# The last attention and the router of a two-layer Perceiver block: tile 3 projected unscaled, the residual added in PSUM, the gate logits taken from the un-normalised sum

### What is the reference?

```python
def _ln(x, g, b, eps=1e-05):
    mu = jnp.mean(x, -1, keepdims=True)
    v = jnp.mean((x - mu) ** 2, -1, keepdims=True)
    return (x - mu) * jax.lax.rsqrt(v + eps) * g + b
def _mha(x, w, b, ow, ob):                      # x: (L=2, N=256, D=256), H=4 heads of 64
    qkv = x @ w.T + b
    ...
    scores = jnp.einsum('nhld,nhmd->nhlm', q, k) / np.float32(np.sqrt(HD))
    attn = jax.nn.softmax(scores, axis=-1)      # over m: two keys
    o = jnp.einsum('nhlm,nhmd->nhld', attn, v)...
    return o @ ow.T + ob
def _moe(x, wg, w1, b1, w2, b2):                # 512 rows, E=8 experts, cap=64 rows each
    gates = jax.nn.softmax(xf @ wg, axis=-1)
    idx = jnp.argmax(gates, axis=-1)
    ...                                         # slot of each row at its expert, rows over cap dropped
    h = jnp.einsum('ecd,edf->ecf', disp, w1) + b1[:, None, :]
    y = (jnp.einsum('ecf,efd->ecd', h, w2) + b2[:, None, :]).reshape(E * cap, D)
    ...
y1 = _ln(x + _mha(x, in_proj_w, in_proj_b, out_proj_w, out_proj_b), ln1_g, ln1_b)
y2 = _ln(y1 + _moe(y1, wg, w1, b1, w2, b2), ln2_g, ln2_b)
```

### Which lines change?

Nothing is changed in what is computed; the order of the sums differs.

- **Pair 0 is finished inside the low-rank attention.** New `LAST_AT` and longer generators: the last piece of tile 2's projection is issued two passes earlier, softmax, values, turning and output projection of pair 0 follow earlier, and the residual and mean and variance stand before the last `oT_lo`; the scaling to y1 follows right behind it.
- **Tile 3 is projected unscaled.** DVE only subtracts the mean; the transposes and the projection use that, and the factor 1/sigma (`rstd`) is applied where the projection is read from PSUM (`scalar_tensor_tensor` with `scale`), together with the bias. ACT copies the transposed tile in DVE's place.
- **Dot products of pair 1 in three parts.** Tile 1's query with its own key is done ahead; tile 3's query with tile 1's key goes to POOL; DVE does the two with tile 3's key.
- **Two keys' values in one product.** With shares that sum to one, o = v1 + a3 (v3 - v1): POOL prepares b - v1, DVE adds the scaled projection to get v3 - v1 (`dv`), multiplies once, and adds v1 for each tile apart.
- **The residual is added in PSUM.** PE multiplies x0 by the identity into the bank (`z1`) in which the output projection then accumulates; DVE takes mean and variance from there.
- **The gate logits come from the un-normalised sum.** With y1 = (z - mean) rstd g + b, the logits are ((z (g wg)) - mean sum(g wg)) rstd + b wg. z (g wg) is x0 (g wg) + o (w6o (g wg)). PE turns g, b and w6o, forms the small products, and ACT copies them; DVE puts the logits of tiles 1 and 3 together in four instructions of 8 columns. The y1 of those tiles is written later, between the one-hot places.
- **The gathering** goes by tile rather than by bank: tiles 0 and 2 first, then 1 and 3. `y1` lies in another buffer, the transfers of the last two expert weights wait for `m_o` 3 in place of 2, and fewer fillers are issued: 15, 3, 9, 6, 12, 12 in place of 21, 3, 40, 5, 5, 31, 5, 12, 12.

```diff
-FILL = (21, 3, 40, 0, 31)
+FILL = (15, 3, 9, 0, 6)
...
-    (49, 51, 53, 54, 55, 58, 59, 64, 69, 71,),
-    (40, 48, 57, 66, 70,),
-    (42, 44, 46, 48, 49, 52, 52, 54, 55, 55, 56, 57, 59, 64, 65, 67, 69,),
+    (49, 51, 53, 54, 55, 58, 59, 60, 67, 68,),
+    (38, 49, 56, 64, 66,),
+    (42, 44, 46, 48, 49, 52, 53, 54, 55, 55, 56, 57, 59, 60, 64, 65, 67, 71, 72, 72,),
...
+            def leave_first():
+                pe.wait_ge(s("m_o"), 1)
+                turn_pair(o6, 0, 6, "m_oT_ps", 0)
...
+                pe.wait_ge(s("m_oT"), 1)
...
+                pe.wait_ge(s("m_y1"), 1)
+                turn_pair(x0, 0, 6, "m_yT_ps", 0)
+                for w in range(2):
+                    for c in range(DC):
+                        mm = pe.transpose(ps[:, 5, (2 * w + c) * P:(2 * w + c + 1) * P], (ln1g, ln1b)[w][:, c * P:(c + 1) * P], ident)
+                mm.then_inc(s("g_ps"), 1)
+                pe.wait_ge(s("x_bo"), B + 3)
+                turn_pair(x0, 0, 4, "m_yT_ps", 1)
+                pe.wait_ge(s("m_qkv0"), 7)
+                for n in range(DC):
+                    for c in range(DC):
+                        mm = pe.transpose(ps[:, 0, (n * DC + c) * P:(n * DC + c + 1) * P], w6o[:, c, n * P:(n + 1) * P], ident)
+                mm.then_inc(s("g_ps"), 1)
...
+                for t in (1, 3):
+                    pe.matmul(z1[t], ident, x0[:, t, :], start=True, stop=False)
...
+                mm.then_inc(s("m_logit"), 1)
+                keep_busy(FILL[2], 7)
+                pe.wait_ge(s("g_in"), 5)
+                for b in range(B):
+                    pe.wait_ge(s("m_o"), 2 + b)
+                    for c in range(DC):
+                        mm = pe.transpose(ps[:, 7 - 7 * b, c * P:(c + 1) * P], o6[:, 2 * b + 1, c * P:(c + 1) * P], ident)
+                    mm.then_inc(s("m_oT_ps"), 1)
+                for c in range(DC):
+                    pe.matmul(ps[:, 5, 0:8], gbT[:, 0, c], wgt[:, c], start=(c == 0), stop=False, skip_group_check=True)
+                for c in range(DC):
+                    pe.matmul(ps[:, 5, 8:16], gbT[:, 1, c], wgt[:, c], start=False, stop=False, skip_group_check=True)
+                for c in range(DC):
+                    for n in range(DC):
+                        mm = pe.matmul(ps[:, 5, 16 + 8 * c:24 + 8 * c], w6oT[:, n, c * P:(c + 1) * P], wgn[:, n], start=False,
+                                       stop=(c == DC - 1 and n == DC - 1), skip_group_check=True)
+                mm.then_inc(s("g_ps"), 1)
+                for t in (1, 3):
...
+                    for c in range(DC):
+                        mm = pe.matmul(z1[t], oT6[:, c, t * P:(t + 1) * P], w6o[:, c, :], start=False, stop=(c == DC - 1))
+                    mm.then_inc(s("m_out"), 1)
...
+                pe.wait_ge(s("g_in"), 6)
+                for t in (1, 3):
+                    for k, (aT, w) in enumerate(((x0T, wgn), (oT6, w6og))):
+                        for c in range(DC):
+                            mm = pe.matmul(ps[:, 4, t * E6:(t + 1) * E6], aT[:, c, t * P:(t + 1) * P], w[:, c, :],
+                                           start=(k == 0 and c == 0), stop=(k == 1 and c == DC - 1))
+                mm.then_inc(s("m_logit"), 1)
...
                 pe.wait_ge(s("m_y1_lo"), 2)
...
+                    for t in (1, 3):
+                        dispatch(t, 1, to, cols)
...
+                act.wait_ge(s("g_ps"), 1)
+                for w in range(2):
+                    act.activation(gbT[:, w], bank(5, a=2 * DC)[:, DC * w:DC * (w + 1)], ACT.Copy, scale=(-1.0, 1.0)[w])\
+                        .then_inc(s("g_in"), 1)
+                weights6(1)
+                turned_pair(1, 4)
...
+                for c in range(DC):
+                    act.activation(wgn[:, c], wgt[:, c], ACT.Identity, scale=gbT[:, 0, c, 0:1]).then_inc(s("g_in"), 1)
+                act.wait_ge(s("g_ps"), 2)
+                act.activation(w6oT, bank(0, a=DC), ACT.Copy).then_inc(s("g_in"), 1)
...
+            pool.wait_ge(s("m_qkv0"), 7)
+            pool.tensor_tensor(pairs(1)[:, 1, 0], qkv[:, 3, 0:256], qkv[:, 1, 256:512], ALU.mult).then_inc(s("m_prod"), 1)
...
+                    yield
+                    dve.wait_ge(s("m_out"), 1)
...
+                    link(dve.tensor_tensor(xs, xs, bank(6, a=2), ALU.add))
+                    norm_stats(x0, 0, (0, 2))
+                    yield
+                    first_norm = norm_apply(x0, 0, (0, 2), ln1g, x0, lambda t: ln1b)
+                    next(first_norm)
+                    publish(next(first_norm), "m_y1")
...
-                first_norm = norm_apply(x0, 0, (0, 2), ln1g, x0, lambda t: ln1b)
-                next(first_norm)
...
+                dve.scalar_tensor_tensor(x0[:, 3, :], x0[:, 3, :], scale, b6o, ALU.mult, ALU.add).then_inc(s("x_bo"), 1)
...
-                link(dve.tensor_tensor(qkv[:, 3, :], ps[:, 0:2, :].rearrange("p b n -> p (b n)")[:, 0:768], b6i, ALU.add))
-                link(queries_times_keys(dve, 1))
-                scores6(1)
-                publish(next(first_norm), "m_y1")
...
-                residual(1, 3)
-                second_norm = norm_apply(x0, 1, (1, 3), ln1g, x0, lambda t: ln1b)
-                next(second_norm)
-                publish(next(second_norm), "m_y1")
+                dve.scalar_tensor_tensor(qkv[:, 3, 0:512], ps[:, 0, :], scale, b6i[:, 0:512], ALU.mult, ALU.add).then_inc(s("m_qkv0"), 1)
...
+                link(dve.tensor_tensor(pairs(1)[:, :, 1], qkv[:, 1:NT:2, 0:256], k3, ALU.mult))
+                dve.tensor_reduce(sc[:, 1, :, 1, :], heads(pairs(1)[:, :, 1]), AX.X, ALU.add)
...
+                dve.scalar_tensor_tensor(dv, ps[:, 1, 0:D], scale, dv, ALU.mult, ALU.add)
+                shares6(1)
+                link(by_share(1, 1, dv, o6[:, 1:NT:2, :]))
+                for t in (1, 3):
+                    dve.tensor_tensor(o6[:, t, :], o6[:, t, :], qkv[:, 1, 512:768], ALU.add).then_inc(s("m_o"), 1)
...
+                        add_eps((1, 3))
+                    dve.scalar_tensor_tensor(x0[:, t, :], z, mv4[:, t, 0:1], ln1g, ALU.subtract, ALU.mult)
...
+                for t in (1, 3):
+                    o = dve.scalar_tensor_tensor(u8[:, t, :], g_sum, mv4[:, t, 0:1], ps[:, 4, t * E6:(t + 1) * E6], ALU.mult,
+                                                 ALU.subtract)
+                link(o)
...
+                for t in (1, 3):
+                    o = dve.scalar_tensor_tensor(lg[:, t, :], u8[:, t, :], rstd4[:, t:t + 1], b_sum, ALU.mult, ALU.add)
...
+                places(0)
+                places(2)
+                for t in (1, 3):
+                    o = dve.scalar_tensor_tensor(x0[:, t, :], x0[:, t, :], rstd4[:, t:t + 1], ln1b, ALU.mult, ALU.add)
+                o.then_inc(s("m_y1"), 1)
+                places(1)
+                places(3)
```

236 lines of the change are left out of this document (136 added, 100 removed).

### What did one profiled run look like?

One profiled execution on the slowest core, in us unless ns is written; L12 is line 12 of the kernel. 1 busy time (PEld: TensorE's weight loads), 2 busy tenths in 40 slices (PEclk: granted clock), 3 DMA queues, 4 the chain that ended last, 5 costly groups with the idle time before them and its releaser, 6 DMA issues.

```text
span 557.0 us, 9530 instructions
## 1 busy us (share of the span) xinstructions
PE 518.1 (93%) x3615; PEld 358.4 (64%) x3615; DVE 355.3 (64%) x849; ACT 286.3 (51%) x623; POOL 72.5 (13%) x64
## 2 busy tenths in 40 slices
PE   7899999899999898999989999899999999988992
PEld 5556564465666564557645678688888788774551
DVE  3885546975546864447364747888889788654235
ACT  2687871626843127575246845888876553021110
POOL 0114141200000000000001220133310111200001
PEclk9999999999999999999999999999999999999997
DMA  8786572000000000000140021022339005960001
GB/s 264 257 255 113 98 146 60 1 1 1 1 0 1 1 29 0 2 0 1 46 181 2 2 98 55 11 69 76 76 115 393 9 1 169 348 241 0 1 1 38
DMA packets 45197, 44.06 MB, mean 79 GB/s; under 512 B 18656, under 2 KB 41184, under 8 KB 45024
## 3 DMA queue, kind: packets, MB, share of 16 engines
q1 hardware_dynamic: 45152, 43.45, 25.8%
HBM read 38.73 MB, written 0.52 MB: 70 GB/s over the span
## 4 chain that ended last, share of the span: by engine, by line
PE 62%; DVE 18%; issue 11%; ACT 6%; POOL 2%; DMA 1%; SPq 0%; DVEq 0%; ACTq 0%; POOLq 0%
PE ps L654 9%; PE ps L683 7%; PE ps L809 6%; PE ps L793 6%; PE ps L668 4%; PE ps L685 4%; PE ps L968 3%; PE ps L993 3%; PE ps L778 2%; PE ps L715 2%; PE ps L766 2%; PE ps L503 2%; DVE mx L1600 1%; ACT arena L1157 1%; ACT arena L1142 1%
## 5 line engine op out<-in xcount | busy, mean ns | idle before, releaser
L654 PE MATMUL ps<-ctx_tr,qtl 128*128 128x512 f16 x384 | 90.7, 379 | 0.7 <-DVE qtl L1493 0.5
L1157 ACT ACTIVATE arena<-ps 128x512 f32<-128x512 f32 x64 | 38.0, 596 | 51.6 <-PE ps L654 51.3
L1600 DVE TENSOR_REDUCE mx<-arena 128x1 f32<-128x512 f32 x64 | 43.2, 682 | 32.2 <-ACT arena L1157 31.6
L654 PEld LDWEIGHTS ps<-ctx_tr,qtl 128*128 128x128 f16 x384 | 36.8, 98 | 38.7 <-issue 1.4
L683 PE MATMUL ps<-ctx_nat,pth 128*128 128x512 f16 x172 | 58.2, 379 | 0.0
L1142 ACT ACTIVATE arena<-arena,small 128x512 f32<-128x512 f32 x64 | 45.8, 715 | 8.2 <-DVE small L1609 8.2
L809 PE MATMUL ps<-arena,ctx_tr 128*128 128x256 f16 x384 | 47.2, 273 | 0.1
L685 PE MATMUL ps<-ctx_nat,ptl 128*128 128x256 f16 x172 | 46.9, 273 | 0.0
L668 PE MATMUL ps<-const,arena 128*128 128x128 f32 x256 | 39.2, 276 | 7.2 <-ACT arena L1142 6.2
L1614 DVE TENSOR_TENSOR ptl<-ps,pth 128x512 f16<-128x512 f32 x43 | 29.5, 688 | 21.7 <-ACT pth L1150 21.6
L1346 POOL TENSOR_TENSOR rstd<-mv,col 128x2 f32<-128x2 f32 x13 | 9.9, 765 | 248.6 <-DVE mv L1453 248.6
(11 more groups left out here) (300 smaller groups left out, 1039.6 us busy)
## 6 DMA issues: line engine op xcount, KB each, us to landing
ctx_nat<-in_w_e SPq DMA_DIRECT2D x8, 1024.0 KB, 7.8
ctx_tr<-in_w_e SPq DMA_DIRECT2D x6, 1024.0 KB, 11.8
work<-in_ctx SPq DMA_DIRECT2D x8, 512.0 KB, 4.7
ctx_tr<-in_ctx SPq DMA_DIRECT2D x8, 512.0 KB, 7.6
work<-in_w_vo SPq DMA_DIRECT2D x8, 512.0 KB, 3.8
ctx_nat<-in_w_l SPq DMA_DIRECT2D x4, 512.0 KB, 5.3
arena<-in_w_e SPq DMA_DIRECT2D x2, 1024.0 KB, 7.5
wts<-in_rows SPq DMA_DIRECT2D x1, 1024.0 KB, 5.1
```

The costliest lines, as they stand in the source:

```text
L654: mm = pe.matmul(ps[:, n % 2, :], qtl[:, qh, d, u * P:(u + 1) * P], CT[:, t0:t0 + KT, kh, d, :], start=(i == 0 and d == 0), stop=(i == 2 a ...
L1157: act.activation(S[:, n % SRING, :], ps[:, n % 2, :], ACT.Copy).then_inc(s("score_copied"), 1)
L1600: dve.tensor_reduce(mx[:, u, c:c + 1], S[:, n % SRING, :], AX.X, ALU.max).then_inc(s("score_max"), 1)
```

### What were the times without the change?

| | |
|---|---|
| runs shown | 556.09, 556.14, 556.87 us |
| median | 556.14 us |
| the profiled execution, first to last instruction | 557.0 us |
| PE busy, share of that | 518.1 us, 93% |
| DVE busy | 355.3 us, 64% |
| ACT busy | 286.3 us, 51% |
| POOL busy | 72.5 us, 13% |
| transfers | 44.06 MB |

### Faster or slower?

Run time went down by 1.0%.

| | before | after |
|---|---|---|
| executions of the first comparison | 556.09 to 556.87 us (4, three of them shown above) | 550.42, 549.06, 551.95, 551.35 us |
| median | 556.29 us | 550.88 us |
| ratio | | 0.9896, 95% interval 0.9874 to 0.9917 |
| profiled execution, first to last instruction | 557.0 us | 548.5 us |

A forecast was written before the change was run, and what follows sets the result against it. No engine was taken as the bound, but a serial chain over PE, ACT, DVE and POOL. Terms +2.9 - 2.1 - 2.0 - 1.0 + 0.9 - 4.8 + 0.3 = -5.8, taken as -5.7: 550.4 us, range 549.2 to 552.9.

The forecast's parts named there:

- End of the low-rank attention: Pair 0's values end earlier, but PE waits for them before the last mix; last out5 ends 2.9 us later.
- Tile 3 to its projection: From the last out5 to the start of tile 3's projection: 2.1 us come back, fillers hold nothing.
- Projection to scores: From tile 3's projection to its scores: 2.0 us shorter, 4.87 us after, with POOL's product hidden.
- Values: Pair 1's values after the scores: one product instead of three, 1.0 us shorter.
- To the output projection: From the values to the output projection: eight small f32 products on PE ahead of it, 0.9 us longer.
- To the router: From the output projection to the router's first step, through the logits: 4.8 us shorter.
- Places and gathering: From the router's steps to the experts' first product: 0.3 us longer, with y1's last halves hidden.
- rival (b): More than forecast: terms at their lower ends, in hand-overs and the low-rank end; -6.9 us, 549.2 us; chance 0.12.
- rival (c): With 89 fillers gone the clock falls in the router's waits; gathering and first expert products take 8.0 more, 558.4; chance 0.05.

The follow-up runs named there:

- two_values: Changed kernel with both keys' values multiplied by their weights again, o = a1*v1 + a3*v3, and POOL's subtraction removed; 550.73 to 552.21 us.
- again: The changed kernel run once more with nothing edited; median 549.60 us of 4, ratio 0.988 to the kernel before.
- mix_first: Changed kernel with the last mix between the turning of pair 0's o6 and its output projection, DVE steps reordered, 13 fillers for 15; 549.38 to 551.30 us.
- narrow_fill: Changed kernel with the nine 256-column f16 products of ones before pair 1's turning replaced by five 8-column f32 ones; median 553.73 us of 6.
- small_early: Changed kernel with small products replacing the nine products of ones, the others moved behind o6's turning and each tile's output projection; median 549.57 us.

### Why was the prediction right, and where not?

1. **End of the low-rank attention, +2.9: measured +2.7 net.** Both new waits of PE stand where forecast (0.24 ahead of L851, 0.69 ahead of L869), but they are 0.93 us together, not 1.5.
2. **Tile 3 to its projection, -2.1: -2.2.** The fillers held nothing.
3. **Projection to scores, -2.0: -1.8** (478.78 to 483.83 is 5.05, forecast 4.87). The tenths are the read with the scale, 0.75 for 512 columns where I took 0.69, and the hand-overs behind it. POOL's product took 1.24 us beside DVE's L1971, not 0.72 to 0.97, and ended 0.05 us ahead of its reader at 482.92: the cover of 0.4 us that I named was gone, and nothing was lost yet. DVE's product beside it took 0.69, as without POOL. POOL ended 0.60 us behind the end of L1971 (482.27), and in the earlier trace rows 0.58 behind the end of DVE's pair (480.51): it fits both rows that POOL's work waits until DVE's operation with two SBUF inputs is over, so that the price is set by how long that still runs and is no ratio. No run takes this product without L1971 beside it. So the contention between POOL and DVE which the Trainium skill states (GPSIMD Engine Reference, section 1, Specifications) was paid by POOL alone here, as in the earlier trace rows, and more than there.
4. **Values, -1.0: -1.1**, and `two_values` prices the second product at 0.61.
5. **To the output projection, +0.9: +0.6.** The eight small products hold it, as said: ACT had both copies at 487.27, PE started at 488.39.
6. **To the router, -4.8: -4.8.** L1994 waits for L956, as said.
7. **Places and gathering, +0.3: -0.4.** This is the step that missed, by 0.7. To the start of the gathering are 3.21 us, as before (492.94 to 496.15, 500.99 to 504.20). I took the 32 products at 4.09 us as before, and added 0.3 although I had the last halves of y1 hidden. The halves were hidden: they end at 497.90 + 0.69 = 498.59, and PE comes to the eight products that read them at 498.9 (24 of 32 behind 496.15). The products took 3.68. The 4.09 before had contained waits for the places (its weight loads stood twice for 0.17 us behind DVE's L1903). That the order by tile removes them is what the two traces suggest; no run undoes the order alone.

The forecast sum was -5.8, taken as -5.7; measured are -6.9, the value that rival (b) gave. But (b) looked for it in the hand-overs and term 1, and 0.7 of the difference came from the gathering, 0.3 from term 5, the rest in tenths. That 550.4 was hit all the same (550.88) is luck, two errors that cancel. The gain between undisturbed executions is 1.2 us larger. The difference of the medians (5.4) is 1.5 smaller than that gain: the changed kernel's median lies 1.9 us above an undisturbed 549.0, that of before 0.4 above 555.9. Its two middle executions make the median, 550.42 with the dip near the start (1.4 us, in the trace) and 551.35 probably with that and the one at the router; none of the four of before reaches the 557.3 and more of its slower executions in the later comparisons. In `again` the difference of the medians is 6.6.

The loss at the router is rival (c), to which I gave 0.05 as some 8 us in every execution (with 4.4 for the gathering, which has no row; it took 4.09); it came, by clocks and times, as 1 us in a part of them. My argument against it was that PE would be busy 2.2 of 4 us, as the same router has before. The first half was right and the second a wrong reading. The emptiest 4 us at the router of before, and 4 us of the changed kernel there (columns as in the earlier trace rows):

```profile
501.00:505.00 4.00, 2.76 (x30) 1.84 (x28) 3.62 (x17) 0.23 (x1) 0.00 (x0) 1.00 0.00 0
```

```profile
492.00:496.00 4.00, 2.30 (x23) 1.57 (x20) 3.40 (x19) 0.00 (x0) 0.24 (x1) 1.00 1.06 395
```

The changed kernel goes down to 2.15 (from 492.5 to 496.5), before to 2.76; it has 12 products of ones ahead of the counting, the changed kernel 6. L943 and L956 are besides 2.9 us of products 8 columns wide that the kernel before did not have; whether they have a part in the router's dip is not tested.

### What carries over to other kernels?

Products that nobody reads can be worth more than the edit: after such a change, look at the granted clock by the microsecond where PE waits, over several executions, and don't take a busy PE for proof that it will hold. Count the fillers that are left at each wait, and compare the emptiest stretch of both kernels. Compare kernels by distances between two of their own instructions, since the start alone moved these executions by 1.4 to 3 us. When a serial chain is shortened, first put work that is ready into the waits of the in-order engine (`mix_first`), and price each part by undoing it at the next place on the chain, not at the end.

### What did the runs show of the hardware?

- The granted clock fell while PE was busy without a gap, when the products were narrow: in `narrow_fill` between 486 and 487, in `small_early` between 485 and 486 (0.84 of that microsecond, 0.50 behind it), each time to 1.2 GHz for over 10 us, with 256-wide products in `narrow_fill` at 1.9 times their time (3.76 against 1.97). In three of six executions of `small_early` the time shows no such fall. The Trainium skill (TensorE: Matmul & The Clock Gate, section "What's actually happening") says that the clock follows how busy PE has been; by that `narrow_fill` should have run like `again`, at 549.6. The trace doesn't bear that out: the run that was busier by the profile lost its clock, and took 553.7.
- The same kernel dips near the start in one execution and not in the next (0.50 at 12 to 14 us in `after`, 1.00 in `again`). That the same holds at the router is inferred from clocks and times.
- A product of 8 columns in f32 costs PE 0.12 us a pass (16 in 1.85), and at 1.2 GHz 0.21 (3.42).
- POOL's product of two SBUF operands of 256 columns took 1.24 us beside DVE's L1971, which reads two as well; the sum of 256 columns right behind it, beside DVE's sum with one SBUF input, took 0.72.
